# A conditional linear layer and an attention layer on one core: the order of work in the first group of batches, rearranged

**Profiler page.** How to read it: one execution, slowest core, us unless ns; L and a number is a source line. 1 busy time by engine, 2 the same in 40 slices (tenths; PEclk the granted TensorE clock), 3 DMA queues, 4 the chain that set the end, 5 groups by cost and what they waited for, 6 DMA issues and landing times.

```text
span 455.6 us, 13688 instructions
## 1 busy us (share of the span) xinstructions
PE 439.2 (96%) x5876; PEld 349.6 (77%) x5876; DVE 286.7 (63%) x352; ACT 129.8 (28%) x207; POOL 130.4 (29%) x79
## 2 busy tenths in 40 slices
PE   6997999999999999999998999999999999999997
PEld 6783777878777888778886688877888788888885
DVE  2647996577627775296643867367762867447742
ACT  1324461245112341142311532123502423122400
POOL 2102460156003450054300642024600543015600
PEclk9998999999999999999999999999999999999999
DMA  6960254014350244303451044501443034300232
GB/s 182 307 172 15 49 137 102 9 24 109 114 133 9 53 110 151 71 3 76 135 154 25 6 95 131 145 10 43 120 142 79 4 71 129 81 3 1 71 119 92
DMA packets 39961, 39.68 MB, mean 87 GB/s; under 512 B 9090, under 2 KB 25570, under 8 KB 39906
## 3 DMA queue, kind: packets, MB, share of 16 engines
q1 hardware_dynamic: 38626, 37.13, 30.9%
q10 hardware_dynamic: 1088, 1.62, 1.1%
q0 software_dynamic: 192, 0.10, 0.1%
HBM read 13.66 MB, written 8.39 MB: 48 GB/s over the span
## 4 chain that ended last, share of the span: by engine, by line
PE 70%; SPq 11%; DVE 8%; DMA 6%; issue 3%; POOL 1%; ACT 1%; DVEq 0%
PE work L783 41%; PE work L822 18%; PE score L849 4%; SPq L224 4%; PE av L864 4%; DMA beta<-in_cond_dram 2%; SPq L212 2%; PE score L746 2%; DMA probT<-probT 2%; SPq L199 1%; SPq L198 1%; DVE rowmax L566 1%; DVE rowsum L570 1%; DVE prob L559 1%; DVE turned_x L538 1%
## 5 line engine op out<-in xcount | busy, mean ns | idle before, releaser
L322 POOL TENSOR_TENSOR prob<-prob,rowmax 128x1024 f32<-128x1024 f32 x32 | 62.1, 1941 | 253.1 <-DVE rowmax L566 253.1
L327 POOL TENSOR_TENSOR prob<-prob,rowinv 128x1024 f32<-128x1024 f32 x32 | 63.0, 1970 | 35.8 <-DVE rowinv L572 35.7
L359 ACT ACTIVATE KT<-work 128x512 f32<-128x512 f32 x30 | 18.0, 599 | 121.0 <-PE work L783 121.0
L559 DVE TENSOR_TENSOR prob<-score,mask 128x1024 f32<-128x1024 f32 x32 | 38.9, 1218 | 20.8 <-PE score L849 20.8
L570 DVE TENSOR_REDUCE rowsum<-prob 128x16 f32<-128x1024 f32 x32 | 38.6, 1206 | 17.4 <-ACT prob L402 17.4
L783 PE MATMUL work<-x1T_h,wkT_l 128*128 128x512 f32 x120 | 48.4, 404 | 0.0
L783 PE MATMUL work<-x1T_h,wqT_l 128*128 128x512 f32 x116 | 47.1, 406 | 0.9 <-DVE x1T_l L543 0.9
L783 PE MATMUL work<-wvT_h,x1T_l 128*128 128x512 f32 x120 | 47.7, 398 | 0.0
L783 PE MATMUL work<-x1T_h,wkT_h 128*128 128x512 f32 x120 | 46.8, 390 | 0.0
L783 PE MATMUL work<-x1T_l,wkT_h 128*128 128x512 f32 x120 | 46.8, 390 | 0.0
L783 PE MATMUL work<-wvT_h,x1T_h 128*128 128x512 f32 x120 | 46.8, 390 | 0.0
(11 more groups left out here) (108 smaller groups left out, 697.8 us busy)
## 6 DMA issues: line engine op xcount, KB each, us to landing
probT<-probT SPq DMA_DIRECT2D x64, 128.0 KB, 2.3
out_dram<-x SPq DMA_DIRECT2D x32, 256.0 KB, 2.0
x_sb<-in_x_dram SPq DMA_DIRECT2D x30, 256.0 KB, 4.2
x1T<-turned_x SPq DMA_DIRECT2D x112, 64.0 KB, 2.0
prob<-in_L_cond_Wk_dram SPq DMA_DIRECT2D x2, 512.0 KB, 8.8
x<-in_L_cond_Wv_dram SPq DMA_DIRECT2D x1, 1024.0 KB, 9.5
x<-in_L_cond_Wo_dram SPq DMA_DIRECT2D x1, 1024.0 KB, 6.1
x1T<-V SPq DMA_DIRECT2D x16, 64.0 KB, 2.0
```

The costliest lines, as they stand in the source:

```text
L322: nc.gpsimd.tensor_tensor(prob[:, c], prob[:, c], broadcast(rowmax, c), ALU.subtract).then_inc(shifted, 1)
L327: nc.gpsimd.tensor_tensor(prob[:, c], prob[:, c], broadcast(rowinv, c), ALU.mult).then_inc(normed, 1)
L559: nc.vector.tensor_tensor(prob[:, c].rearrange("q (r p) k -> q r p k", r=R), score[:, :, n * 256:(n + 1) * 256].rearrange("q r (p k) -> q ...
```

**Timings so far.**

| what | value |
|---|---|
| median of three runs | 457.81 us |
| the profiled execution: its own time, its span | 457.46 us, 455.6 us |
| PE busy | 439.2 us, 96% of the span |
| VectorE, ScalarE, GpSimd busy | 286.7, 129.8, 130.4 us |
| PE busy in 0 to 20, 35 to 45, 65 to 70 us | 15.64 of 20, 6.64 of 10, 3.22 of 5 us |
| granted clock in 40 to 45 us, elsewhere up to 90 us | 0.66, 1.00 |
| share of the DMA engines' time in 10 to 20 us | 1.01 to 1.07 |
| VectorE busy in 40 to 65 us | 23.74 of 25 us |
| table load of ScalarE, its first copy (128x512) | at 8.49 us for 1.28 us, at 9.78 us for 0.60 us |
| one copy or subtraction of 128x512 on VectorE | 0.65 to 0.69 us |
| last copy of the causal mask on VectorE | from 6.98 us for 0.19 us |

**Computes.**

```python
x = x + einsum('bct,bcd->bdt', x, cond_w[idx])     # x: (64, 64, 512), cond_w: (200, 64, 64)
q = proj(x, Wq) * minimum(precision, 4.0)          # proj: einsum('bsd,ed->bse'), 16 heads of 32
k = proj(x, Wk);  v = proj(x, Wv)                  # all W: (512, 512)
scores = where(causal, q @ k.T / sqrt(32), finfo.min)
out = softmax(scores) @ v                          # per batch and head, 64 x 64 scores
x = x + einsum('bsd,ed->bse', out, Wo)
```

**Change tried.** All of it lies in the first section and ahead of it. On VectorE the two masks stand in front of the split of wv, whose four subtractions come together behind the turns of x1; the last row sum comes behind the low parts of the next group's input. The wv weights are moved through the buffer `attnT_h` in place of `x1T`. All of a queue's conditional weights are issued in front of the second half of x; wq's later chunks and the precision go to another place or queue. ScalarE uses its copy function once on one element, early. The first conditional layer, its transposes and the product q0 go by token halves, with eight warm-up matmuls in place of 14 behind the first weight. The first attention waits for each V pair by itself and goes pair by pair.

```diff
--- before.py
+++ after.py
@@ -35,7 +35,7 @@
 
     FIRST = {"wq0": 0, "wq1": 1, "q0": 0, "wk0": 3, "q1": 2, "wk1": 1, "k0": 0, "wq2": 3, "k1": 2, "wq3": 1, "q2": 0,
              "wk2": 3, "q3": 2, "wk3": 1, "k2": 0, "k3": 2, "wo0": 3, "v0": 0, "wo1": 1, "v1": 2, "wo2": 3, "v2": 0,
-             "wo3": 1, "v3": 2}
+             "wo3": 2, "v3": 1}
     STEADY = {f: n % 2 for n, f in enumerate("q0 k0 q1 k1 q2 k2 q3 k3 v0 v1 v2 v3 o0 o1 o2 o3".split())}
     BANKS = 4
 
@@ -114,6 +114,7 @@
         tri = sb("tri", [P, P])
         mask = sb("mask", [P, S])
         idx = sb("idx", [1, B], I32)
+        first_use = sb("first_use", [1, 1])
         beta = sb("beta", [P, B])
         rowmax = sb("rowmax", [P, C, SLOTS])
         rowsum = sb("rowsum", [P, C, SLOTS])
@@ -202,6 +203,8 @@
 
         turned_wv = V[:].rearrange("q p d -> q (p d)").rearrange("q (j c b) -> q j c b", c=C, b=B32)
 
+        moved_wv = attnT_h[:].bitcast(F32)
+
         block = ctx.enter_context(nc.Block())
 
         @block.sync
@@ -217,25 +220,23 @@
                 for b in batches:
                     load_one_w(sp, g, b, loaded[b])
 
-            def move_turned(turned, moved):
+            def move_turned(to, turned, moved):
 
                 for k in range(R):
                     for i in range(R):
-                        sp.dma_start(x1T[k * B32:(k + 1) * B32, :, i * P:(i + 1) * P],
+                        sp.dma_start(to[k * B32:(k + 1) * B32, :, i * P:(i + 1) * P],
                                      turned[i * B32:(i + 1) * B32, k:R * C:R, :, :].rearrange("q c p b -> q c (p b)")
                                      ).then_inc(moved, 16)
 
             def move_x1T(g):
                 sp.wait_ge(x1_turned, g * PAIRS).then_inc(moving, 1)
-                if isinstance(g, int) and g == 1:
-                    sp.wait_ge(wv_low, C)
-                else:
+                if not (isinstance(g, int) and g == 1):
                     sp.wait_ge(x1T_low, g * C)
-                move_turned(turned_x1, x1T_moved)
+                move_turned(x1T, turned_x1, x1T_moved)
 
             def move_wv():
                 sp.wait_ge(wv_turned, C)
-                move_turned(turned_wv, wv_moved)
+                move_turned(moved_wv, turned_wv, wv_moved)
 
             def move_prob(g, n):
                 sp.wait_ge(turned, g * C + 2 * n + 2)
@@ -252,13 +253,14 @@
             sp.dma_start(idx[:, :], idx_v).then_inc(idx_loaded, 16)
             sp.dma_start(x_sb[0:HALF, 0], x_v[0, 0, :, 0]).then_inc(x0_loaded[0], 16)
             sp.wait_ge(idx_loaded, 16)
-            load_w(0, W0_SP[:2], w0_loaded)
+            load_w(0, W0_SP, w0_loaded)
             sp.dma_start(x_sb[0:HALF, 1], x_v[0, 0, :, 1]).then_inc(x0_loaded[1], 16)
-            load_w(0, W0_SP[2:], w0_loaded)
+            sp.dma_start(beta[:, :], precision.rearrange("b o -> o b").to_broadcast([P, B])).then_inc(beta_loaded, 16)
+            sp.dma_start(raw["wq"][:, 1], w_chunks["wq"][:, 1]).then_inc(wq_loaded[1], 16)
             sp.dma_start(raw["wk"][:, 0:2], w_chunks["wk"][:, 0:2]).then_inc(wk_loaded[0], 16)
             sp.dma_start(raw["wv"], w_chunks["wv"]).then_inc(raw_loaded["wv"], 16)
+            sp.dma_start(raw["wq"][:, 2:4], w_chunks["wq"][:, 2:4]).then_inc(wq_loaded[2], 16)
             sp.dma_start(raw["wk"][:, 2:4], w_chunks["wk"][:, 2:4]).then_inc(wk_loaded[1], 16)
-            sp.dma_start(beta[:, :], precision.rearrange("b o -> o b").to_broadcast([P, B])).then_inc(beta_loaded, 16)
 
             def section(sec, gen):
                 g = sec.g
@@ -346,14 +348,13 @@
         def _(act):
             act.dma_start(raw["wq"][:, 0], w_chunks["wq"][:, 0]).then_inc(wq_loaded[0], 16)
             act.dma_start(x_sb[HALF:P, 0], x_v[0, 1, :, 0]).then_inc(x0_loaded[0], 16)
+
+            act.wait_ge(ident_ready, 1)
+            nc.scalar.activation(first_use[:, :], ident[0:1, 0:1], ACT.Copy)
             act.wait_ge(idx_loaded, 16)
-            for b in W0_ACT[:2]:
+            for b in W0_ACT:
                 load_one_w(act, 0, b, w0_loaded[b])
             act.dma_start(x_sb[HALF:P, 1], x_v[0, 1, :, 1]).then_inc(x0_loaded[1], 16)
-            for b in W0_ACT[2:]:
-                load_one_w(act, 0, b, w0_loaded[b])
-            act.dma_start(raw["wq"][:, 1], w_chunks["wq"][:, 1]).then_inc(wq_loaded[1], 16)
-            act.dma_start(raw["wq"][:, 2:4], w_chunks["wq"][:, 2:4]).then_inc(wq_loaded[2], 16)
 
             def copy(o, i):
                 return nc.scalar.activation(o, i, ACT.Copy)
@@ -372,7 +373,7 @@
             def wv_hi(c):
                 act.wait_ge(wv_moved, 16 * R * R)
                 copy(wT_h["wv"][:, c, :].rearrange("q (p i b) -> q i p b", p=PAIRS, b=B32),
-                     x1T[:, c, :].rearrange("q (i p b) -> q i p b", p=PAIRS, b=B32)).then_inc(wv_high, 1)
+                     moved_wv[:, c, :].rearrange("q (i p b) -> q i p b", p=PAIRS, b=B32)).then_inc(wv_high, 1)
 
             def x1_copy(g, gen, p):
                 act.wait_ge(layer_full, 2 * g + p // 2 + 1)
@@ -414,9 +415,9 @@
                 weight_high(sec, "wq", 2)
                 k_copy(sec, 1)
                 weight_high(sec, "wq", 3)
+                weight_high(sec, "wk", 2)
                 for c in range(C):
                     wv_hi(c)
-                weight_high(sec, "wk", 2)
                 for p in range(PAIRS):
                     x1_copy(1, 1, p)
                 weight_high(sec, "wk", 3)
@@ -469,9 +470,11 @@
 
             weight_high(section_first, "wq", 0)
             x1_copy(0, 0, 0)
+            x1T_high_0(0)
+            x1T_high_0(1)
             x1_copy(0, 0, 2)
-            for p in range(PAIRS):
-                x1T_high_0(p)
+            x1T_high_0(2)
+            x1T_high_0(3)
             weight_high(section_first, "wq", 1)
             first_section(section_first)
             with act.Fori(1, G - GENS, GENS) as g:
@@ -509,7 +512,7 @@
             def wv_lo(c):
                 dve.wait_ge(wv_high, c + 1)
                 nc.vector.tensor_tensor(wT_l["wv"][:, c, :].rearrange("q (p i b) -> q i p b", p=PAIRS, b=B32),
-                                        x1T[:, c, :].rearrange("q (i p b) -> q i p b", p=PAIRS, b=B32),
+                                        moved_wv[:, c, :].rearrange("q (i p b) -> q i p b", p=PAIRS, b=B32),
                                         wT_h["wv"][:, c, :].bitcast(F32).rearrange("q (p i b) -> q i p b", p=PAIRS,
                                                                                  b=B32),
                                         ALU.subtract).then_inc(wv_low, 1)
@@ -607,22 +610,20 @@
                 weight_low(sec, "wq", 3)
                 add_eye(1)
                 q_scale(sec, 2)
-                wv_lo(0)
-                wv_lo(1)
                 mask_scores(0, 0)
                 mask_scores(0, 1)
                 weight_low(sec, "wk", 2)
                 max_rows(0, 0)
                 q_scale(sec, 3)
                 max_rows(0, 1)
-                wv_lo(2)
-                wv_lo(3)
                 weight_low(sec, "wk", 3)
                 for p in range(PAIRS):
                     turn_x1(1, 1, p)
+                for c in range(C):
+                    wv_lo(c)
                 sum_rows(0, 0)
+                weight_low(sec, "wo", 0)
                 sum_rows(0, 1)
-                weight_low(sec, "wo", 0)
                 turn_prob(0, 0)
                 turn_prob(0, 1)
                 mask_scores(0, 2)
@@ -633,9 +634,9 @@
                 weight_low(sec, "wo", 2)
                 sum_rows(0, 2)
                 weight_low(sec, "wo", 3)
-                sum_rows(0, 3)
                 for c in range(C):
                     x1T_lo(1, c)
+                sum_rows(0, 3)
 
             def section(sec, gen):
                 g = sec.g
@@ -698,14 +699,16 @@
             dve.wait_ge(tri_ready, 1)
             nc.vector.tensor_copy(mask[0:HALF, :], tri[0:HALF, 0:HALF]).then_inc(mask_ready, 1)
             nc.vector.tensor_copy(mask[HALF:P, :], tri[HALF:P, HALF:P]).then_inc(mask_ready, 1)
-            weight_low(section_first, "wq", 0)
             dve.wait_ge(eye_ready, 2)
             add_eye_0(0)
+            weight_low(section_first, "wq", 0)
             add_eye_0(1)
             x1_copy_0(1)
+            x1T_low_0(0)
+            x1T_low_0(1)
             x1_copy_0(3)
-            for p in range(PAIRS):
-                x1T_low_0(p)
+            x1T_low_0(2)
+            x1T_low_0(3)
             weight_low(section_first, "wq", 1)
             dve.wait_ge(beta_loaded, 16)
             nc.vector.tensor_scalar(beta[:, :], beta[:, :], BETA_MAX, None, ALU.min).then_inc(beta_ready, 1)
@@ -784,18 +787,20 @@
                         n += 1
                 last.then_inc(full[sec.bank(f)], 1)
 
-            def first_q(sec):
-
-                bank = start_fill(sec, "q0")
-                for half in range(2):
-                    pe.wait_ge(x1T_low, 2 * half + 2)
```

(45 more changed lines are left out.)

**Outcome.** Change in run time: -1.5%.

The changed kernel takes 450.02 us, the median of four runs (449.42 to 452.36), against 457.43 us for the kernel before (four runs): 0.9847 of the time, with a 95% interval of 0.9805 to 0.9889, or 7.4 us less.

A forecast was written before the change was run, and what follows sets the result against it. PE was taken to bound the kernel with 96% of the span; terms of 3.0, 3.9 and 1.8 us sum to 8.7, leaving 448.8 of 457.46 us; a little added for new waits gives 449.3 us (446.5 to 453.5).

The forecast's parts named there:

- three waits of the first group: In the first 70 us, the only place where PE waits, the change shortens three waits, together 8.7 us.
- The start: First layer, then q0: q0's second token half at about 14.3 us in place of 18.03, counted as 3.0 us, not 3.7.
- The masks in front: Next group's layer: its 3.36 us wait and low clock go; v0 near 47.2 us in place of 51.13, 3.9 us.
- the low clock of the next group's conditional layer: After its wait for the masks the layer takes 3.61 us at clock 0.66; masks right behind the scores remove this.
- The end of the section: First attention's 0.89 us wait for V and the 0.89 us wait for x1's low parts go, together 1.8 us.
- The strongest way to no gain: x's second half lands late; wv's split stretches to 1.6 us apiece beside GpSimd and holds v0: about 456.5 us.

**Why the prediction was right.**

The forecast was 449.3 us (446.5 to 453.5) from three waits of the first group that would go; measured were 450.02 us, 7.4 us below the kernel before. The main cause, by the two traces, is the order of VectorE's list behind the first scores; the earlier start of the first group is the second. In the kernel before VectorE waited 3.83 us for wv's high part, which hung on wv's transfers, and spent 1.29 us on half of wv's split before it masked scores that had long been there (a split is a high part on ScalarE, then a low part on VectorE):

```profile
36.42 2.19 ACT L359 ACTIVATE wvT_h<-x1T 128x512 fp32r<-128x512 f32 x4 [5.98 <-DMA x1T<-V]
...
37.09 1.29 DVE L511 TENSOR_TENSOR wvT_l<-x1T,wvT_h 128x512 fp32r<-128x512 f32 x2 [3.83 <-ACT wvT_h L359]
```

The masks started at 38.30 us. With the masks in front they started at 32.00 us, 0.13 us after the scores, and v0, the first quarter of V's projection, went from 51.13 to 44.42 us, 6.7 us earlier, of which 2.23 us had been gained before the scores. With this order alone in the kernel before, it took 454.95 us against 458.22, and v0 started at 47.71 us; with the rearranged start alone it took 453.85 us.

- *The start (loads, early table, token halves) was to bring the second token half of q0 3.0 us forward; it gave 2.27.* The forecast counted copies and transposes from the mask's copy on to 14.3 us, and allowed 0.7 us for slow transfers; measured were 15.76 us. The first half of the first conditional layer started at 8.07 us, not 7.5, behind a conditional weight that landed late, the second half waited 0.26 us for x, and the steps themselves took some 0.6 us more than counted. What the forecast did not see is on what the gain hangs: with the small transfer of the input precision put back behind the weights, q0 was as early as in the changed kernel, but VectorE waited 3.37 us for the precision and the kernel took 453.51 us. Conversely that transfer moved alone in the kernel before gained nothing (458.82 against 457.94 us); in its trace wv then landed 0.70 us too late. So neither brings the start's gain alone; what each of its other parts is worth was not run.
- *The masks in front were to give 3.9 us at v0; they gave 4.4* (6.71 less 2.27), and v0 then waited for wv's split, as forecast (0.81 us). The forecast's reason was half wrong: it counted the low clock of the next group's conditional layer (3.61 us at 0.66) as time that comes back. With matmuls put into PE's wait ahead of that layer in the kernel before, the layer took 1.95 us, and the kernel gained nothing measurable (457.2 against 458.22 us, a ratio of 0.9938 to 1.0008): PE then waited 1.79 us for wk's last low part, and from the end of the masks to k3, the last quarter of K's projection, it was 7.23 us with either clock. That stretch belonged to VectorE. The size came out right because v0 was read from VectorE's list as well.
- *The end of the section, the attention's wait for V and the next q0's wait for x1's low parts, was to give 1.8 us; it gave 1.0* (7.69 less 6.71): 0.5 us at the attention and 0.5 us at q0. q0's first product still waits 0.62 us for the first low part of x1.
- *Not forecast: 1.4 us given back at once.* The last row sum, now behind x1's low parts, holds GpSimd's normalising, the transposes behind it and the next section's q0 scaling; q1 waits 1.27 us for that. It is the price of low parts that run beside no GpSimd work: with the sum put back, q1's wait went, the four low parts took 4.13 us in place of 2.50, the next section's k0 came 3.55 us later, and the kernel took 450.74 us, the same within the measurement.
- *Not forecast either: about 1.6 us that came back later.* The gain is 6.3 us at the next section's attention and 7.9 us at the last one. The trace before has waits of 0.5 and 0.6 us for transposed scores in two later sections that the trace after lacks, and one of 0.87 us for a residual that the trace after has elsewhere (0.88 us). These are single executions; that the change caused this isn't shown. That the total came out within 0.7 us of the forecast is therefore in part luck: the start and the end gave 1.5 us less than forecast, the masks 0.5 us more, and the two amounts that nobody forecast nearly cancel.

The strongest way to no gain that the forecast named, wv's split stretched beside GpSimd to 1.6 us apiece, did not happen: with GpSimd idle there the four took 2.45 us together. How the 7.4 us divide between start and masks is not settled: alone the start took 453.85 us (ratio 0.9847 to 0.9947) and the order of the masks 454.95 us (0.9873 to 0.9943), where the kernel before took 458.22, so each is shown to gain, but the times don't rank them. That the masks are the larger part is read from single executions of the kernels before and after, up to v0.

**What to carry to other kernels.**

Read an in-order list for calls that wait on something slow ahead of calls whose input has long been there: moving masks in front of a split that hung on a transfer took 3.3 us off the kernel by itself. A low clock in a stretch that another engine would hold anyway costs nothing there; look at what the next product waits for before counting the cycles back. And when work starts earlier, follow every small transfer that it will now be the first to need: 32 KB behind the weights took 3.5 us of the gain away.

**What the runs showed of the hardware.**

A subtraction of two 128x512 tensors that both lie in the on-chip memory SBUF took VectorE 0.61 us (four in 2.45) with GpSimd idle, and 1.6 us (two in 3.21 us) in the kernel before beside GpSimd's subtractions of 128x1024, two of which took 4.21 us there and 3.77 us in the changed kernel; x1's four low parts took 2.50 us with GpSimd idle, and 4.13 us beside its normalising with the sum put back. The Trainium skill, page "SBUF — State Buffer", section "SBUF: two separate sides", says that a VectorE operation with two inputs in SBUF and a GpSimd operation that reads SBUF exclude each other for the whole instruction; the traces agree that they hinder each other, with those numbers.

Each fall of the granted clock seen here came behind idle time of PE: 0.66 in 40 to 45 us of the kernel before behind an idle 3.36 us, 0.57 in 24 to 28 us behind a wait of 1.89 us when the precision was put back, 0.62 in 64 to 67 us behind two waits of 1.02 and 1.28 us when the last sum was put back, 0.56 in 52 to 55 us behind the wait of 1.79 us in the kernel with the filled wait. Inside each of them whole microseconds stood at 0.50, the lower of the clock's two levels. Not every wait brought a fall: one of 1.74 us in that same kernel, just behind the filling matmuls, and one of 2.09 us ahead of the first layer in the kernel before left it at 1.00. The fall at 40 us cost nothing as far as k3; those at 24 and 52 us fell on products that v0 stood behind, and with them v0 came about 1.6 and 1.5 us later.

The precision's 32 KB, issued behind the weights at 8.79 us, landed at 19.9 us in one execution; in two others with the same order of loads VectorE could use them only at 20.85 and 21.72 us. Issued ahead of wk and wv, they landed after 3.9 us in the changed kernel, but after 7.5 us where this transfer alone was moved. So here a transfer's place in the order counted for more than its size.
